# Loads of s and x for output tiles 3 to 7 of the closing chunk, issued by ScalarE instead of SyncE

## The diff under test

ScalarE's program gets the loads of s and x for output tiles 3 to 7 of the closing chunk. It issues those of a tile in the step of that tile's own unit, behind the silu of the tile before. They wait, as they did on SyncE, for the multiply with s and the sum with x three tiles back. SyncE issues the loads for tiles 0 to 2 as before, and between the store of y and the load of the partial sum it issues nothing.

```diff
--- before.py
+++ after.py
@@ -1124,12 +1124,29 @@
                 s.activation(t[:, 2 * i:2 * i + 2, :], t[:, 2 * i:2 * i + 2, :], AF.Silu, bias=0.0,
                              scale=sd_sb[:, 2 * n + i:2 * n + i + 1]).then_inc(gate_done, 1)
 
+        def hid_rows(t, p, h):
+            return t[256 * h:256 * (h + 1), 1024 * p:1024 * (p + 1)].rearrange(
+                "(i r) t -> r i t", r=128)
+
+        def load_last_s(n):
+            s.wait_ge(sg_done, 2 * (8 + n - 3) + 2)
+            s.dma_start(out=xb_tile(n % 3).rearrange("p (i t) -> p i t", i=2),
+                        in_=hid_rows(s_dram, 1, n)).then_inc(srl_landed[n % 3], 16)
+
+        def load_last_x(n):
+            s.wait_ge(y_done, 2 * (8 + n - 3) + 2)
+            s.dma_start(out=xb_tile(3 + n % 3).rearrange("p (i t) -> p i t", i=2),
+                        in_=hid_rows(xt_in, 1, n)).then_inc(xrl_landed[n % 3], 16)
+
         s.wait_ge(ffnc_landed, 48)
         for u in range(NU + 1):
             if u < NU:
                 copy_x1(u)
             if u >= 1:
                 consume(u - 1)
+            if u >= 3 and ends(u - 3) and UNITS[u - 3][3] + 3 < 8:
+                load_last_s(UNITS[u - 3][3] + 3)
+                load_last_x(UNITS[u - 3][3] + 3)
             if EP0 <= u <= EP0 + 14 and (u - EP0) % 2 == 0:
                 gate_early((u - EP0) // 2)
 
@@ -1327,9 +1344,6 @@
                     load_s(n)
                     load_x_rows(n)
             store_tile(u)
-            if ends(u) and h + 3 < 8:
-                load_s(h + 3)
-                load_x_rows(h + 3)
             if dn + 3 < len(downs):
                 load_acc(downs[dn + 3])
         for i in range(4):
```

## The program it belongs to

```python
xn = _layernorm(x, axis=-1)
s = _L0_attn_ref(xn, ln_w, wq, wk, wv, wo)         # windowed attention, W = 512
g = _silu(_L0_ffn_ref(xn, w_gate, w_up, w_down, s_gate, s_up, s_down))
x = x + s * g

# _L0_ffn_ref, weights int8 with a float scale for each output column
gate = jax.nn.silu(_qmatmul(x, w_gate, s_gate))
up = _qmatmul(x, w_up, s_up)
fuse = gate * up
return _qmatmul(fuse, w_down, s_down)
```

## The kernel as it stood

| | before |
|---|---|
| time, median of 2 runs | 3707.56 us (3413.66 and 4001.45) |
| profiled execution, its own time | 3397.62 us |
| span of the profiled core (core 2) | 3396.0 us |
| spans of the 8 cores | 3365.7 to 3396.0 us |
| mean granted TensorE clock, die 0 / die 1 | 0.984 / 0.982 |
| PE busy | 3190.5 us (94%) |
| DVE busy | 2274.2 us (67%) |
| ACT busy | 930.9 us (27%) |
| POOL busy | 595.7 us (18%) |
| DMA, mean over the span | 155 GB/s |

### Its profile

One profiled execution on the slowest core, in us unless ns is written; L12 is line 12 of the kernel. 1 busy time (PEld: TensorE's weight loads), 2 busy tenths in 40 slices (PEclk: granted clock), 3 DMA queues, 4 the chain that ended last, 5 costly groups with the idle time before them and its releaser, 6 DMA issues.

```text
span 3396.0 us, 53171 instructions; the slowest of 8 cores (3365.7 to 3396.0 us)
## 1 busy us (share of the span) xinstructions
PE 3190.5 (94%) x17024; PEld 1534.9 (45%) x17024; DVE 2274.2 (67%) x3355; ACT 930.9 (27%) x1654; POOL 595.7 (18%) x499
## 2 busy tenths in 40 slices
PE   3799999999869999999999999999999999999995
PEld 1355555555524444444444444444444444444442
DVE  4688667566436765676666676888657766766675
ACT  2478667577401111110110111122111101101111
POOL 0223113122100000003002103523100030021034
PEclk9999999999979999999999999999999999999998
DMA  9899999987992235226324526588442272254277
GB/s 230 139 180 164 164 166 114 149 107 110 124 162 88 87 124 186 87 88 251 123 88 178 197 88 176 213 262 250 171 174 88 104 261 99 90 202 172 88 232 216
DMA packets 298331, 525.94 MB, mean 155 GB/s; under 512 B 83920, under 2 KB 231504, under 8 KB 255440
## 3 DMA queue, kind: packets, MB, share of 16 engines
q0 software_dynamic: 177552, 285.26, 36.1%
q1 hardware_dynamic: 120512, 237.27, 24.3%
HBM read 386.21 MB, written 100.66 MB: 143 GB/s over the span
## 4 chain that ended last, share of the span: by engine, by line
PE 83%; DMA 5%; SPq 3%; DVE 3%; issue 3%; ACT 2%; POOL 0%; DVEq 0%; POOLq 0%; ACTq 0%
PE bk L484 65%; PE pj L398 13%; SPq L1214 2%; DMA acc<-acc_scr 2%; PE pv L450 2%; PE ptp L434 2%; DMA x<-x 1%; PE scw L418 1%; SPq L1167 1%; DMA qa<-x 1%; DVE sc L671 1%; ACT p L1006 0%; DVE x L636 0%; DMA s_scr<-srow 0%; ACT xn L973 0%
## 5 line engine op out<-in xcount | busy, mean ns | idle before, releaser
L484 PE MATMUL bk<-xb,wqd 128*128 128x512 bf16 x3072 | 704.5, 379 | 0.0
L1067 ACT ACTIVATE dh<-bk 128x512 f32<-128x512 f32 x192 | 114.5, 596 | 1395.9 <-PE bk L484 1395.8
L484 PE MATMUL bk<-xb,wp 128*128 128x512 bf16 x2048 | 483.6, 379 | 0.0
L484 PE MATMUL bk<-xb,wr 128*128 128x512 bf16 x2048 | 464.4, 379 | 0.9 <-DVE dh L801 0.9
L484 PEld LDWEIGHTS bk<-xb,wqd 128*128 128x128 bf16 x3072 | 300.6, 98 | 362.5
L484 PE MATMUL bk<-fb,wqd 128*128 128x512 bf16 x1536 | 361.6, 385 | 39.3 <-DVE acc L796 39.3
L398 PE MATMUL pj<-xn2T,wring 128*128 128x512 bf16 x1344 | 316.6, 380 | 2.2 <-DVE t L648 2.2
L484 PEld LDWEIGHTS bk<-xb,wr 128*128 128x128 bf16 x2048 | 200.3, 98 | 242.8 <-issue 1.4
L484 PEld LDWEIGHTS bk<-xb,wp 128*128 128x128 bf16 x2048 | 200.4, 98 | 241.6
L1380 POOL DMA_DIRECT2D wr<-wgu x128 | 68.7, 537 | 1300.7 <-PE bk L484 1286.4
L671 DVE TENSOR_REDUCE sc<-scw 128x1 f32<-128x640 f32 x256 | 209.3, 818 | 103.5 <-PE scw L426 95.2
(11 more groups left out here) (96 smaller groups left out, 3661.9 us busy)
## 6 DMA issues: line engine op xcount, KB each, us to landing
wr<-wgu POOLq DMA_DIRECT2D x128, 1024.0 KB, 5.0
wr<-wd POOLq DMA_DIRECT2D x64, 1024.0 KB, 5.1
acc_scr<-acc SPq DMA_DIRECT2D x56, 1024.0 KB, 4.8
acc<-acc_scr SPq DMA_DIRECT2D x56, 1024.0 KB, 6.9
wring<-wq POOLq DMA_DIRECT2D x32, 1024.0 KB, 15.3
wring<-wo POOLq DMA_DIRECT2D x32, 1024.0 KB, 13.0
x<-x SPq DMA_DIRECT2D x16, 1024.0 KB, 10.4
s_scr<-srow SPq DMA_DIRECT2D x64, 256.0 KB, 8.0
```

The source lines that it names most:

```text
L484: ins = pe.matmul(ps[:], left[:, k, :], right(u, blk, k), start=(start and k == 0), stop=(k == 7), skip_group_check=True)
L1067: s.activation(dh[u % 3][:, 0, :], x_bank(u)[:], AF.Copy, bias=0.0, scale=1.0).then_inc(x1_done, 1)
```

## Timing with the edit

Change in run time: -0.5%.

| | before | after |
|---|---|---|
| time, median of all runs | 3414.2 us (38 runs) | 3401.97 us (39 runs) |
| ratio of the undisturbed runs, 95% interval | | 0.995 (0.9932 to 0.9967) |
| profiled execution, its own time | 3397.62 us | 3382.48 us |
| span of the profiled core | 3396.0 us (core 2) | 3380.8 us (core 6) |
| PE busy, whole span | 3190.5 us (94%) | 3174.6 us (94%) |

Some executions of either kernel are disturbed, with a lower TensorE clock on one die or both; they are in the medians of the first row and not in the ratio. The ratio means that the kernel became about 17 us faster (3414 x 0.005; by the interval 11 to 23 us): a small gain, clear of noise.

The account below looks back on a forecast made before the run. In the closing chunk TensorE waits, through VectorE and GpSimd, for late partial sums while the DMA engines are nearly full. Minus 27 us of waits plus 20 us given back, from 3405.6 us, gives 3398 us, range 3375 to 3424.

Parts of the forecast that it names:

- The limit in the chunk: Closing chunk from 3290 us: TensorE idles 27.0 us for VectorE, which waits on GpSimd's sum; DMA engines nearly full until 3370.
- The partial sum lands in about 11 us: Closing chunk: with half as much ahead of it in its queue, landing falls from 21.8 us to about 11 us.
- TensorE's wait for the partial sums goes, 27.0 us: Closing chunk: TensorE's waits behind the partial sums go, worth at most 27.0 us, 0.8% of the span.
- s and x land late and give back 3 to 5 us in each of five tiles, some 20 us in all: Closing chunk, five tiles: s and x, issued later by ScalarE, give back 15 to 25 us in all.
- The sum: Whole kernel: minus 27 plus 20, some 7 us less, from 3405.6 us to 3398 us.
- The strongest way to slower: Closing chunk: s and x about 11 us late in five tiles, 55 us against 27 saved, 3434 us; slower 0.03.

## Review

### Why the forecast time held and where its sum was wrong

The forecast was 3398 us and no change beyond 2%, with some 7 us gained. The kernel became 0.5% faster, about 17 us (0.9932 to 0.9967 of the time before), and inside the range. That 3398 us lies so near the measured 3401.97 us is partly luck: less than half of the gain was forecast, from two terms that were both too large and of opposite sign.

**Main cause.** In the closing chunk (the last eight output tiles), TensorE waited for partial sums that landed late because the loads of s and x, 2 MB a tile, went ahead of them while the DMA engines were full. The change lets them go behind. The partial sum lands 12.4 us after its issue instead of 19.4 us (means of 8 cores), TensorE idles 7.8 us instead of 22.4 us in the chunk, and the chunk takes 126.6 us instead of 141.7 us. With the loads of s and x cut to an eighth and all else as before, the chunk took 119.0 us with 5.3 us idle: it is these bytes. With s and x only issued behind the partial sum on SyncE's one queue it took 127.3 us with 11.9 us idle, and with s and x only issued one tile later on it, 128.7 us with 13.3 us idle: either way to get them out from ahead of the partial sum gives most of the gain. With both at once, everything on SyncE's queue, it took 124.6 us with 8.0 us idle: it is not the second queue.

**The limit in the chunk** (TensorE waits for VectorE, VectorE for GpSimd's sum, GpSimd for the partial sum, and the DMA engines are full): right.

**The partial sum lands in about 11 us** (half of the 21.8 us of the core that was read): nearly right, 12.6 us on the profiled core; as the mean of 8 cores it went from 19.4 to 12.4 us, which is less than halved.

**TensorE's wait for the partial sums goes, 27.0 us**: this term was too large, put into the sum in full. It was read from the slowest core; the mean of the 8 cores was 22.4 us, and 14.6 us of it went. 5.3 us stay even when s and x hardly load, most of it in the last unit, where VectorE multiplies the tile before with s ahead of freeing the bank, the buffer that holds TensorE's product (4.31 us in one wait on core 0).

**Not in the sum: the clock.** The long waits were followed by products at the lower clock. In the kernel before, core 2 (start us, us, idle before):

```profile
3308.41 3.37 PE L484 MATMUL bk<-fb,wqd 128*128 128x512 bf16 x8 [7.21 <-DVE acc L796]
...
3318.53 1.89 PE L484 MATMUL bk<-fb,wp 128*128 128x512 bf16 x8
...
3327.25 3.57 PE L484 MATMUL bk<-fb,wqd 128*128 128x512 bf16 x8 [5.10 <-DVE acc L796]
```

Eight products take 3.37 and 3.57 us behind these two waits (7.21 and 5.10 us) and 1.89 us between them. With fewer waits the mean granted clock in the chunk rose from 0.91 to 0.97 and the same products took 99.4 us instead of 104.3: 4.9 us gained that I hadn't counted.

**s and x land late and give back 3 to 5 us in each of five tiles, some 20 us in all**: this is the step that failed, in size. They do land late, and GpSimd waited for x 14.1 us in all (mean of 8 cores), where it never waited before. But what came back is 4.4 us, all behind the last product (19.3 us instead of 15.0). Most of that is not the last x: GpSimd took the late x of the last tile but one ahead of its part of the last tile, so that VectorE could go on only 3.4 us after the last product, where it had been 0.2 us. The last x came 1.4 us after the product with s, where GpSimd's sum had followed it by 0.1 us. x also landed a little sooner than in the kernel before, 15.8 us against 18.0 us (means for tiles 3 to 7; 19.4 us was the core that was read). That a late x in the earlier tiles delays only a sum for which TensorE doesn't wait at once is my reading. With the partial sum issued first and s and x not delayed, on one queue, nothing was given back: GpSimd never waited for x, and it took 15.0 us behind the last product.

**The sum**: -27 + 20 = -7 us was forecast. In the chunk it was -14.6 - 4.9 + 4.4 = -15.1 us. The two missed sizes, 27 for 14.6 and 20 for 4.4, had opposite signs and partly cancelled, and the clock's 4.9 us was not in it.

**The strongest way to slower** (s and x late by 11 us in each of five tiles, 3434 us) did not happen: GpSimd's waits for x came to 14.1 us in all, not 55, VectorE's for s to 0.6 us, and 4.4 us came back. The 11 us also set x against the wrong moment. They took x as needed at the product with s, at 3381.80 us; it is GpSimd's sum that reads x, 1.4 us later (core 2 before):

```profile
3383.16 2.34 POOL L1426 TENSOR_TENSOR acc<-acc,xb 128x1024 f32<-128x1024 f32 x1 [2.74 <-DVE acc L897]
```

**The queue.** The Trainium skill, page "DMA: Bandwidth & Descriptors", section "Issuing engines are not separate DMA queues", states that transfers started by different engines run on the same 16 DMA engines and interleave, so that a second issuing engine only saves time at the issue. The runs agree: with the loads on ScalarE's queue a tile earlier than in the change, the partial sum, with only y ahead of it in its own queue, still took 16.5 us (15.7 us in the same order on one queue), and the change's order on one queue did as well as on two.

### What to carry to other kernels

When the DMA engines are full, sort the loads by when each is waited for, and count what goes ahead of the one on the critical path, in its queue and beside it; moving loads to another engine's queue doesn't take their bytes out of the way, issuing them behind or later does. Don't delay them further than needed: near the end a late load has nothing to hide it, neither in the last tile nor, where an engine takes its work in order, in the one before. A load's landing time in the old profile includes the queue that the change removes, so it is a poor price for the same load afterwards; and a wait of the slowest core is a poor price for the mean of eight.

### What the runs showed of the hardware that I had not expected

The clock part came on top of the waits, and I had not counted it. In the kernel before, core 2, a wait of 1.57 us left the next eight products at full speed, and one of 9.47 us didn't:

```profile
3360.91 1.89 PE L484 MATMUL bk<-fb,wqd 128*128 128x512 bf16 x8 [1.57 <-DVE acc L796]
...
3377.45 3.57 PE L484 MATMUL bk<-fb,wqd 128*128 128x512 bf16 x8 [9.47 <-DVE acc L796]
```

3.57 us for eight is 446 ns each, 1.9 times the 236 ns of the others: near the ratio of the levels 1.2 and 2.4 GHz. Over the chunk this adds a third to the gain from the waits themselves (4.9 us beside 14.6). Stores, too, land later when loads move beside them: y's stores landed in 10.1 us with s and x a tile earlier on ScalarE's queue, against 7.0 us in the kernel before (means of 8 cores). That is not the second queue's doing, as they took 10.6 us with everything on SyncE's queue and the partial sum first; what sets it no run here shows.
